# A time-mixing kernel: output projection in plain float32, two output tiles, another periodic order

### What does this kernel compute?

```python
h = layernorm(x)                                   # over the 512 channels
xr, xk, xv = (h * m + shifted * (1 - m) for m in (time_mix_r, time_mix_k, time_mix_v))
r, k, v = xr @ W_r.T, xk @ W_k.T, xv @ W_v.T       # 16 heads of 32 channels
wkv = scan over time of (k, v)                     # running maximum, sum and weighted sum
rwkv = sigmoid(r) * wkv
mean, var = of rwkv over (time, channels of a head), for each sequence and head
normed = (rwkv - mean) * rsqrt(var + 1e-5) * ln_gamma + ln_beta
x = x + normed @ W_o.T                             # the output projection
h2 = layernorm(x)                                  # expert e takes tokens e*256 .. e*256+255 of each sequence
x = x + (silu(h2 @ w1[e]) * (h2 @ w3[e])) @ w2[e]
```

### What was edited?

The output projection multiplies the normalised block `rw` and the loaded weight `w_o` directly as float32, one product for each of the four chunks instead of three; `y_hi`, `y_lo`, the halves of the weight, and the operations that make them are gone. `xout` has two tiles, each with its own semaphore of stores. The lists of all five engines are ordered anew; a block's transposes now all stand in the period before its own, and part of a block's scan moves over the border of the period. The loop has one more period at its end. Cut to its core:

```diff
-FIRST, LAST = -1, 1
+FIRST, LAST = -1, 2
...
-        w_hi = sb("w_hi", [P, 4, C, D], F32R)
-        w_lo = sb("w_lo", [P, 4, C, D], F32R)
+        w_hi = sb("w_hi", [P, 3, C, D], F32R)
+        w_lo = sb("w_lo", [P, 3, C, D], F32R)
+        w_o = sb("w_o", [P, C, D])
...
-        y_hi = sb("y_hi", [P, 2, C, P], F32R)
-        y_lo = sb("y_lo", [P, 2, C, P], F32R)
...
-        xout = sb("xout", [P, 1, D])
+        xout = sb("xout", [P, 2, D])
...
@@ SyncE @@
             def period(s):
                 q = s - NB
                 load_x(s + 1, 1)
+                load_x(s + 1, 2)
                 load_x(s + 1, 0)
                 load_x(s + 1, 3)
                 load_residual(q - 1, 0)
+                load_residual(q - 1, 1)
                 store(q - 1, 0)
-                load_x(s + 1, 2)
-                load_residual(q - 1, 1)
+                load_residual(q - 1, 2)
                 store(q - 1, 1)
-                load_residual(q - 1, 2)
                 store(q - 1, 2)
...
@@ TensorE, out_product @@
-                pe.wait_ge(ylo_made, t + 1)
+                pe.wait_ge(y_made, (q + 1) * C)
...
                 for g in range(C):
-                    hi, lo = y_hi[:, n % 2, g, :], y_lo[:, n % 2, g, :]
-                    pe.matmul(out_bank(q, n), hi, w_hi[:, 3, g, :], start=(g == 0), stop=False)
-                    pe.matmul(out_bank(q, n), hi, w_lo[:, 3, g, :], start=False, stop=False)
-                    mm = pe.matmul(out_bank(q, n), lo, w_hi[:, 3, g, :], start=False, stop=(g == C - 1))
+                    mm = pe.matmul(out_bank(q, n), rw[:, g, rows(q)][:, n * P:(n + 1) * P], w_o[:, g, :],
+                                   start=(g == 0), stop=(g == C - 1))
...
@@ TensorE @@
             def period(s):
                 q = s - NB
+                head_squares(s - 2)
+                project(s - 1, KIND_R, 1, range(C))
                 project(s - 1, KIND_R, 2, range(C))
-                turn(s, 2)
-                turn(s, 3)
-                out_product(q - 1, 0)
-                out_product(q - 1, 1)
                 project(s - 1, KIND_R, 3, [0])
                 project(s - 1, KIND_R, 3, [1])
+                out_product(q - 1, 0)
                 project(s - 1, KIND_R, 3, [2])
                 project(s - 1, KIND_R, 3, [3])
-                out_product(q - 1, 2)
+                out_product(q - 1, 1)
                 project(s, KIND_K, 0, [0])
                 project(s, KIND_K, 0, [1])
                 project(s, KIND_K, 0, [2])
+                out_product(q - 1, 2)
...
                 project(s, KIND_K, 3, [1])
+                turn(s + 1, 0)
                 project(s, KIND_K, 3, [2])
                 project(s, KIND_K, 3, [3])
+                out_product(q - 1, 3)
                 project(s, KIND_V, 0, [0])
                 project(s, KIND_V, 0, [1])
-                turn(s + 1, 0)
-                out_product(q - 1, 3)
...
                 project(s, KIND_V, 3, [2])
+                turn(s + 1, 1)
+                project(s, KIND_R, 0, [0])
                 project(s, KIND_V, 3, [3])
-                project(s, KIND_R, 0, [0])
                 project(s, KIND_R, 0, [1])
+                turn(s + 1, 2)
                 project(s, KIND_R, 0, [2])
                 head_means(s - 1)
                 project(s, KIND_R, 0, [3])
-                head_squares(s - 1)
-                project(s, KIND_R, 1, range(C))
-                turn(s + 1, 1)
+                turn(s + 1, 3)
...
@@ GpSimd @@
-            def y_low(q, n):
...
@@ ScalarE @@
-            def y_high(q, n):
...
@@ VectorE, residual @@
-                    if t >= 1:
-                        dve.wait_ge(x2_stored, 16 * t)
+                    if t >= 2:
+                        dve.wait_ge(x2_stored[n % 2], 16 * (t // 2))
...
@@ VectorE @@
             def period(s):
                 q = s - NB
+                mass_carry(s - 1, 1)
+                head_variance(s - 2)
+                x_stats(s + 1, 0)
+                x_stats(s + 1, 1)
+                head_affine(s - 2)
+                x_moments(s + 1, 0)
+                x_stats(s + 1, 2)
+                gap(s - 1, 1)
+                add_v(s - 1, 0)
+                mix(s, KIND_K, 0)
                 accumulate(s - 1, 0)
                 accumulate(s - 1, 1)
                 past_minus_v(s - 1, 0)
-                x_stats(s + 1, 0)
                 residual(q - 1, 0)
```

More of the change, by code:

```diff
@@ L107, in time_mixing @@
         xres_loaded = [sem(f"xres_loaded{n}") for n in range(2)]
-        x2_stored = sem("x2_stored")
+        x2_stored = [sem(f"x2_stored{n}") for n in range(2)]
         tail_loaded = [sem(f"tail_loaded{n}") for n in range(XIN)]
@@ L127, in time_mixing @@
         (chan_stats, head_sum, head_copied, dev_made, dev_sq, dev_sum, head_var, head_log, head_rstd,
-         scale_made, shift_mul, shift_made, y_made, yhi_made, ylo_made, out_summed, x2_made) = map(
+         scale_made, shift_mul, shift_made, y_made, out_summed, x2_made) = map(
             sem, ("chan_stats", "head_sum", "head_copied", "dev_made", "dev_sq", "dev_sum", "head_var", "head_log",
-                  "head_rstd", "scale_made", "shift_mul", "shift_made", "y_made", "yhi_made", "ylo_made",
+                  "head_rstd", "scale_made", "shift_mul", "shift_made", "y_made",
                   "out_summed", "x2_made"))
@@ L134, in time_mixing @@
         x2_tiles = x2.rearrange("(n p) d -> n p d", p=P)
-        stage = [rw[:, :, n * D:(n + 1) * D] for n in range(4)]
+        stage = [rw[:, :, n * D:(n + 1) * D] for n in range(3)] + [w_o[:]]
         def mixes(s):
@@ L148, in out_tile @@
         def out_tile(q, n):
-            return xin[:, n, :] if tail(q) else xout[:, 0, :]
+            return xin[:, n, :] if tail(q) else xout[:, n % 2, :]
         def ends(s):
@@ L201, in store @@
                 sp.wait_ge(x2_made, t + 1)
-                sp.dma_start(x2_tiles[t], out_tile(q, n)).then_inc(tail_stored[n] if tail(q) else x2_stored, 16)
+                sp.dma_start(x2_tiles[t], out_tile(q, n)).then_inc(tail_stored[n] if tail(q) else x2_stored[n % 2], 16)
                 if tail(q) and mixes(q + 1):
@@ L237, in _ @@
                 period(s)
-            sp.wait_ge(x2_stored, 16 * (BLOCKS - NB) * TT)
+            for stored in x2_stored:
+                sp.wait_ge(stored, 16 * (BLOCKS - NB) * TT // 2)
             for stored in tail_stored:
@@ L276, in mix_low @@
                                  mix_hi[:, c, :].bitcast(F32), ALU.subtract).then_inc(lo_made, 1)
-            def y_low(q, n):
[L279 to L283, removed]
             def period(s):
-                q = s - NB
-                y_low(q - 1, 0)
-                y_low(q - 1, 1)
                 difference(s, 0)
+                mix_low(s - 1, KIND_R, 3)
                 difference(s, 1)
-                y_low(q - 1, 2)
                 difference(s, 2)
                 mix_low(s, KIND_K, 0)
+                difference(s, 3)
                 mix_low(s, KIND_K, 1)
-                difference(s, 3)
-                y_low(q - 1, 3)
                 mix_low(s, KIND_K, 2)
@@ L305, in period @@
                 mix_low(s, KIND_R, 2)
-                mix_low(s, KIND_R, 3)
             weight_low(KIND_K)
@@ L374, in out_product @@
                     pe.wait_ge(head_var, q // NB + 1)
-                pe.wait_ge(ylo_made, t + 1)
+                pe.wait_ge(y_made, (q + 1) * C)
+                if t < TT:
+                    pe.wait_ge(w_loaded[3], 16)
                 if not tail(q):
@@ L638, in period @@
                 q = s - NB
+                copy_turned(s, 3)
+                mix_high(s - 1, KIND_R, 3)
+                head_rstds(s - 2)
+                keep_argument(s - 1, 0)
+                mass_log(s - 1, 1)
+                normed(q - 1, 0)
+                keep_argument(s - 1, 1)
                 normed(q - 1, 1)
@@ L641, in period @@
                 normed(q - 1, 3)
[L642 to L645, removed]
+                keep(s - 1, 0)
+                x_log(s + 1, 0)
                 add_argument(s - 1, 2)
-                copy_turned(s, 3)
-                keep_argument(s - 1, 2)
-                acc_carry(s - 1, 1)
                 add_argument(s - 1, 3)
                 add(s - 1, 1)
-                y_high(q - 1, 2)
+                x_rstd(s + 1, 0)
+                keep_argument(s - 1, 2)
                 keep_argument(s - 1, 3)
+                mix_high(s, KIND_K, 0)
+                acc_carry(s - 1, 1)
                 keep(s - 1, 1)
-                mix_high(s, KIND_K, 0)
                 sigmoid_r(s - 1, 0)
                 sigmoid_r(s - 1, 1)
-                mix_high(s, KIND_K, 1)
-                y_high(q - 1, 3)
-                log_carry(s, 0)
+                sigmoid_r(s - 1, 2)
                 share(s - 1, 0)
                 share(s - 1, 1)
[L663 to L667, removed]
+                mix_high(s, KIND_K, 1)
+                mix_high(s, KIND_K, 2)
+                peak_carry(s, 0)
                 sigmoid_r(s - 1, 3)
```

(82 more changed lines are left out.)

### What does the profiler show before the change?

How to read it: one execution, slowest core, us unless ns; L and a number is a source line. 1 busy time by engine, 2 the same in 40 slices (tenths; PEclk the granted TensorE clock), 3 DMA queues, 4 the chain that set the end, 5 groups by cost and what they waited for, 6 DMA issues and landing times.

```text
span 2530.0 us, 28475 instructions
## 1 busy us (share of the span) xinstructions
PE 2314.6 (91%) x9936; PEld 1844.6 (73%) x9936; DVE 1233.3 (49%) x1567; ACT 1209.3 (48%) x1955; POOL 784.7 (31%) x599
## 2 busy tenths in 40 slices
PE   4777888888888887899999999999999999999999
PEld 3655666666666665688888888888888888888887
DVE  6889998999889982315115115115115115114112
ACT  5878888888888973323223223223223223222221
POOL 4334444444445533231231221231230230330220
PEclk9887999999999998899999999999999999999999
DMA  3010111111112114323232232222223223223211
GB/s 100 17 31 20 38 59 51 51 51 54 59 51 70 42 42 139 111 84 90 64 92 84 63 92 83 72 83 85 83 71 92 76 71 96 72 71 96 70 48 59
DMA packets 166326, 175.97 MB, mean 70 GB/s; under 512 B 13616, under 2 KB 103728, under 8 KB 166192
## 3 DMA queue, kind: packets, MB, share of 16 engines
q1 hardware_dynamic: 166192, 174.12, 22.4%
HBM read 140.52 MB, written 33.55 MB: 69 GB/s over the span
## 4 chain that ended last, share of the span: by engine, by line
PE 59%; DVE 0%; ACT 0%; DMA 0%; issue 0%; SPq 0%; ACTq 0%
PE gate_ps L1218 6%; PE up_ps L1220 6%; PE gate_ps L1220 6%; PE up_ps L1218 6%; PE up_ps L1219 6%; PE gate_ps L1219 6%; PE down_ps L1247 6%; PE down_ps L1249 6%; PE down_ps L1248 6%; PE turn_ps L1211 1%; DMA xt<-x 0%; DVE xt L1364 0%; DVE xT_lo L1371 0%; DVE bn L1354 0%; DVE mv L1358 0%
## 5 line engine op out<-in xcount | busy, mean ns | idle before, releaser
L1181 POOL TENSOR_TENSOR w_lo<-w_in,w_hi 128x512 fp32r<-128x512 f32 x176 | 224.2, 1296 | 1101.6 <-ACT w_hi L1277 1101.6
L1381 DVE TENSOR_TENSOR hid<-up_ps,gated 128x512 f32<-128x512 f32 x176 | 121.8, 692 | 823.6 <-PE up_ps L1220 822.7
L1299 ACT ACTIVATE gated<-gate_ps 128x512 f32<-128x512 f32 x176 | 105.2, 598 | 667.3 <-PE gate_ps L1220 667.2
L346 PE MATMUL acc_ps<-mix_hi,w_hi 128*128 128x512 f32 x768 | 322.3, 420 | 88.2 <-DVE G L797 43.2
L275 POOL TENSOR_TENSOR mix_lo<-mixed,mix_hi 128x512 fp32r<-128x512 f32 x192 | 275.5, 1444 | 396.3 <-ACT mix_hi L482 396.3
L348 PE MATMUL acc_ps<-mix_hi,w_lo 128*128 128x512 f32 x768 | 313.5, 408 | 0.0
L347 PE MATMUL acc_ps<-mix_lo,w_hi 128*128 128x512 f32 x768 | 313.3, 408 | 0.0
L1218 PE MATMUL gate_ps<-xT_hi,w_hi 128*128 128x512 f32 x704 | 278.8, 396 | 2.8 <-DVE xT_lo L1371 2.8
L1247 PE MATMUL down_ps<-w_hi,hid_hi 128*128 128x512 f32 x704 | 279.7, 397 | 0.0
L1220 PE MATMUL gate_ps<-xT_hi,w_lo 128*128 128x512 f32 x704 | 278.5, 396 | 0.0
L1219 PE MATMUL gate_ps<-xT_lo,w_hi 128*128 128x512 f32 x704 | 278.5, 396 | 0.0
(11 more groups left out here) (126 smaller groups left out, 4092.1 us busy)
## 6 DMA issues: line engine op xcount, KB each, us to landing
w_in<-w SPq DMA_DIRECT2D x264, 256.0 KB, 3.4
xres<-x SPq DMA_DIRECT2D x112, 256.0 KB, 2.9
xin<-x SPq DMA_DIRECT2D x64, 256.0 KB, 2.8
xt<-x SPq DMA_DIRECT2D x32, 512.0 KB, 4.2
out<-xout SPq DMA_DIRECT2D x64, 256.0 KB, 3.2
x<-xout SPq DMA_DIRECT2D x48, 256.0 KB, 2.0
vv<-x SPq DMA_DIRECT2D x16, 256.0 KB, 2.9
x<-xin SPq DMA_DIRECT2D x16, 256.0 KB, 2.0
```

What stands on the lines that cost most here:

```text
L346: pe.matmul(acc_ps[:, g, :], hi, mix_hi[:, c, :], start=(c == 0), stop=False)
L1181: g_.tensor_tensor(w13_lo[:, f % R, n], w13_in[:, f % 2, n], w13_hi[:, f % R, n].bitcast(F32), ALU.subtract).then_inc(w13_low, 1)
```

### How long did it take before?

| | before |
|---|---|
| time, median of 3 (lowest to highest) | 2531.03 us (2530.27 to 2534.12) |
| profiled execution: time, span | 2531.75 us, 2530.0 us |
| busy share of the span: PE, DVE, ACT, POOL | 91%, 49%, 48%, 31% |
| first residual of layer one, and last into `xout` | start at 300.4 and 950.7 us |
| residuals of the last four blocks (into `xin`) | start from 964.3 to 1006.8 us |
| first transpose of the second layer | 1017.3 us |

### What was predicted before the run?

VectorE was taken to bound the periods with output, at about 53 us of work, TensorE close behind at 52. Terms −41, perhaps −5 and +10 gave −36 us: 2495 us, range 2466 to 2524.

### Faster or slower?

New time over old: 0.9979, so close to no change.

| | before | after |
|---|---|---|
| time, median (lowest to highest) of 11 runs each | 2531.22 us (2528.69 to 2534.12) | 2526.36 us (2522.81 to 2529.27) |
| ratio, 95% interval | | 0.9979 (0.997 to 0.9989) |
| profiled execution: time, span | 2531.75, 2530.0 us | 2525.52, 2523.8 us |

What follows compares the result with a forecast made beforehand.

Steps and rivals of the forecast that it cites:

- a period falls from 57.9 to about 54.5 us because the residual's hole closes and 53 us of VectorE's work remain: Periods with output: twelve fall from 57.9 to about 54.5 us, some other waits forming; −41 us in all.
- the residual's hole: VectorE's largest wait, 5.11 us behind the transfer into xres; forecast to close with two residual loads ahead of the first store.
- Four copies on ScalarE and the low halves on GpSimd go, "neither of them the limit": Output projection: four y_hi copies of 0.62 us a period and their low halves go, from engines said not to limit.
- Float32 costs 3.7 us more of TensorE a period, hidden: Output projection: a tile goes from 2.8 to 3.7 us; TensorE then needs about 52 of VectorE's 53 us.
- Some 10 us more in the last four blocks: Last four blocks, TensorE's alone: 16 × 0.9 = +14 us, of which 10 is charged.
- 5 us from the periods without output: The five periods without output: a gain of perhaps 5 us.
- The way to the other side, TensorE as the limit: Float32 products and single output bank make TensorE the limit: 59 us a period plus tail, 2555 us; slower given 0.14.

### Why was the prediction wrong?

The direction held and the size did not: −36 us forecast, −4.9 us measured, and 2526.36 us lies above the range of 2466 to 2524.

**The main cause.** VectorE sets the period, and its work is not of a fixed length: instructions with two inputs in SBUF are held up by GpSimd's. In a further kernel, the changed one with x loaded a period ahead, VectorE is busy 54.3 of 55.5 us; cutting GpSimd's low halves to 16 of 512 columns there took VectorE from 54.3 to 48.8 us and the period from 55.5 to 51.2 us, 64 us of the kernel, while cutting three quarters of the float32 product left the period at 55.5. So a wait that is closed on VectorE pays only a part of its length. The change itself shows it: against the old order with the float32 product alone, the new order took 3.3 us a period out of VectorE's waits and put 2.9 us into its busy time.

Of the 30 us between the forecast and the measured −6.2 us of the two profiled executions, some 22 are missing in the periods with output, and 6.5 at the start and in the periods without.

**The step that failed: a period falls from 57.9 to about 54.5 us because the residual's hole closes and 53 us of VectorE's work remain.** That left 1.5 us a period for other waits, for which the forecast gives no row; 3.1 were measured. The residual's hole closed, 4.5 us a period. But a wait of 2.5 us for x came in its place (0.3 before): in SyncE's list the load that VectorE wants first stands behind one that waits for TensorE's turns of the block before, and behind a store, and in the period looked at it left only 0.3 us ahead of its use. And VectorE's busy time, taken for fixed, rose by 0.75 us, from 52.1 to 52.9; that it came to the forecast's 53 is luck, for the 53 was read 0.9 us too high. The two operations on A and vv took 2.1 us more together, of which the others gave back 1.3. −4.5 + 2.3 + 0.75 and smaller waits make the measured −1.6 us (57.6 to 56.0, on the mean of eight periods; the 57.9 was a single one). Nor was the hole worth its length: with the residual loads alone put first in the old order the kernel took 2530.4 us, beside 2531.6, because in the old order the product's own chain (normalise, high, low, product) ended 1.4 us before the transfer landed. And loading x a period ahead in the changed kernel took away the 2.5 us of waiting for x, yet only 0.5 us of the period, 7 us of the kernel, since VectorE's busy time rose by 1.4 us and other waits by 0.6.

**Four copies on ScalarE and the low halves on GpSimd go, "neither of them the limit".** Wrong for GpSimd, by way of VectorE. With the float32 product alone (and one more place in the ring of blocks), in the old order and with the old wait, VectorE's busy time fell from 52.1 to 50.0 us and the kernel took 2525.2 us. That part alone gives the measured gain; the new order and the second tile together add nothing that can be measured, and one tile in place of two gave 2526.7 us.

**Float32 costs 3.7 us more of TensorE a period, hidden.** Hidden it is, and the cost is smaller: from start to start, a 128-token tile took 8 records of 0.43 us, 3.43 us and not 3.7, where 12 records of 0.23 us took 2.8, so 2.6 us more a period. (The mean of 603 ns in the row of line 374 is that of records which overlap.) The Trainium skill, in "FP8 and Floating Point Precision", section "TensorE Precision Notes", gives true FP32 four passes through the array; the two records of 0.43 us for one product, against one of 0.23 for a float32r product, are 3.7 times, which is near it.

**Some 10 us more in the last four blocks.** Right: 51.5 us from first to last residual instead of 42.5, and 24.9 with x ahead and a quarter of the product, so this part hangs on TensorE.

**5 us from the periods without output.** From the first block's first scan to the fifth's it was 2.4 us, and the first scan came 4.0 us later. From the second block on, the period there stays at 54.6 to 54.7 us, with VectorE busy 51.7 instead of 48.9 us of it: again waits turned into longer instructions, and 2.5 us of those left are for x. At the start VectorE waits 9.4 us for the high halves of the weights, where it waited 5.7; why they come later stays open.

**The way to the other side, TensorE as the limit.** It did not come about: with a quarter of the product, in the kernel with x ahead, TensorE was busy 45.1 instead of 51.3 us a period, and the period did not move.

### What carries over to other kernels?

Before a wait is priced at its length, look for the condition that would have held the instruction next, and try the wait alone: here 1.4 us stood behind 5.1. Where VectorE sets the pace, compare the durations of one instruction with and without GpSimd beside it: GpSimd's work can be the cheapest time to take out, though it never shows as a wait, and VectorE's busy time is no floor. In an in-order list of transfers, look at what each entry waits for: here the load that was wanted first stood behind one whose buffer came free late, and the wait was as long where no store stood ahead of them.

### What did the runs show of the hardware?

An instruction of VectorE over 128x1024 with both inputs in SBUF went from 1.23 to a median of 2.15 us beside GpSimd, and a copy of 128x4, which has one input, from 0.17 to 1.28 us. The one that began second waited: of 55 large operations of VectorE during which a GpSimd instruction began, none was lengthened, and 77 of the 99 that began during one were. GpSimd's own low halves over 128x512 went from a mean of 1468 to 1670 ns between 400 and 1000 us from before to after. The size of it was not expected: cutting the low halves gave back 5.4 of 54.3 us of VectorE's busy time a period. A float32 product of 128x128 by 128x512 shows as two records that start 0.43 us apart.
